# Attention and routed LoRA layer on eight cores: late modulation rows split three ways, output weights loaded ahead of them, query blocks 0 and 7 moved

## The chip, the cores and the metric

The kernel runs as one program on the 8 cores of a Trainium2 chip (two dies of four). Each core computes 512 of the 2 x 2048 token rows of the output; cores exchange nothing. The metric is the device time of the slowest core in microseconds (us). Engines: TensorE (PE; its weight loads are PEld), VectorE (DVE), ScalarE (ACT), GpSimd (POOL), and SyncE (SP), which issues every DMA from one queue in program order. All engines run their own instruction streams and meet at semaphores.

## The reference, cut to what matters

```python
mod = (_silu(c) @ wmod).reshape(2, 6, 1, -1)          # wmod: 1024 x 6144
sa, ca, ga, sb, cb, gb = (mod[:, i] for i in range(6))
ga = (2 * (ga >= 0) - 1) * jnp.maximum(jnp.abs(ga), 0.25)   # gb likewise
h = _layernorm(x) * (1 + ca) + sa
x = x + ga * attention(h, Wq, Wk, Wv, Wo)             # 32 heads, 8 key/value heads of 32, rotary, causal
h = _layernorm(x) * (1 + cb) + sb
x = x + gb * (h @ W.T + b + routed_lora(h))           # one of four ranks per row
```

x is 2 x 2048 x 1024, Wq and Wo 1024 x 1024, Wk and Wv 1024 x 256. The modulation has 6 x 1024 values per batch entry, in 48 blocks of 128. Blocks of sa and ca (16) are needed for the first normalised rows; ga and gb (16, the gates) and sb and cb (16) only behind attention.

## The kernel before

**Modulation.** A block is one VectorE instruction: 128 rows of the transposed wmod, 1024 values each, multiplied with silu(c) and summed (line 1070). The 16 blocks of sa and ca are the lead (`modulation`, loads of 1 MB for two blocks). The other 32 are the late rows (`late_block`): each is a load of 512 KB into one of three buffers and one block, placed inside attention.

**First stage (to about 219 us).** Every core computes keys and values for all 2048 rows of its batch entry in four chunks of 512 rows: load x, mean and variance (L1094 to L1102), normalise (L1107), transpose on TensorE (L1418), scale and shift on ScalarE (L870, L871), split into a high and a low part on GpSimd (L721), then key blocks (L1448) and value tiles (L1464). Keys are rotated on VectorE (`rotate`, four instructions) and stored to memory as high and low parts. GpSimd copies the core's own columns of each chunk (`own_part`, L738). From them come the 8 query blocks (L1448 again, 24 matmuls each), for which the weights Wq are split in high and low parts on ScalarE (L887) and VectorE (L1113) or GpSimd. Query block 0 stands between chunk 3's value tiles 0 and 1, blocks 1 and 2 behind the chunk, and blocks 3 to 7 in quarters between the first rounds of maxima. Queries are rotated, stored, and loaded again in the order of heads.

**Attention.** 8 groups (one key/value head each) of 40 steps. A step is one score product of up to 512 columns (L1507) and one exponential (L1002). Beside it run, for the group that follows, 40 rounds of maxima: a product on TensorE (L1481) into one of four banks, and a maximum over it on VectorE (L1191). Eight steps before a group starts its maxima are complete, turned (L1491), split (L1207, L1209) and laid into the queries as two shift rows by a DMA (L576). Products with the values (L1521) and denominators (L1532) follow the steps; GpSimd adds tiles in pairs for the latter (L825), eight pair sums per group: the first waits for step 7, the fourth for step 27. Four reciprocals (L1224) of the group before stand at steps 9, 11, 13 and 15. Late rows stand at steps 8, 13, 18, 23 (and 28 in groups 0 to 3) of groups 0 to 6.

**Last group.** It has no maxima. At its start VectorE finishes the gates (`final_gates`, eight tiny instructions, L1178 to L1181), SyncE stores them in a scratch of memory (L652), loads the first three of eight pieces of the output weights (L665), then the adapter and router weights (L671 to L673), then further pieces as buffers come free. VectorE splits six pieces (L1234, L1242); TensorE multiplies the first with the finished groups at step 12 (L1555). Behind attention come the rest of Wo, the second normalisation, W and the adapters.

The order is written out in the program: tables of steps (`LATE_IN`, `EARLY_PIECES`, `WO_STEP`) and straight lists on every engine. SyncE's order is the order of its code:

```python
for j in range(sum(LATE_IN[:g]), sum(LATE_IN[:g + 1])):
    if j + LATE_BUFS < LATE:
        load_late(j + LATE_BUFS)
```

## Time and profile before

| what | value |
|---|---|
| time, median of 3 runs | 711.82 us (711.28 to 714.24) |
| profiled execution, its own time | 714.27 us |
| its span (first to last instruction), core 5, the slowest | 712.5 us |
| spans of the eight cores | 698.8 to 712.5 us |
| mean granted clock, cores 0 to 7 | 0.927 0.920 0.913 0.926 0.900 0.901 0.922 0.906 |
| PE / DVE / ACT / POOL busy | 87% / 67% / 39% / 42% of the span |
| chain that ended last | PE 59%, DVE 20%, DMA 14%, ACT 2%, POOL 2% |
| DMA | 79.07 MB, mean 111 GB/s |

The chain is followed back from the last instruction, at each step to what released it. The granted clock is a share of TensorE's full 2.4 GHz; 0.50 is its lower level, 1.2 GHz. A busy share is an average over stages with different limits, so the rows below are taken from single stages. A wait in square brackets is idle time of the engine just before the instruction, with what ended it.

### The profile page before, as it was taken

The page shows a single profiled execution, that of the slowest core. Times are in us where ns is not written, and L with a number is a line of the kernel's source. Part 1 is how long each engine was busy: PE and PEld are TensorE (multiplying, and loading weights), DVE is VectorE, ACT ScalarE, POOL GpSimd, SP SyncE. Part 2 cuts the span into 40 slices and gives each one's busy share as a digit, 9 for nine tenths or more (in the row PEclk, how much of TensorE's full clock was granted, in tenths as well). Part 3 has the DMA queues.
Part 4 walks back from the last instruction along what each step waited for, and adds up shares of the span by engine and source line. Part 5 has one row for each costly group of instructions (what it writes and reads, how often), then busy time and mean ns, then how long its engine had stood idle before and what let it go on. Part 6 is the DMA issues. An engine that isn't in the chain of part 4 may idle for free.

```text
span 712.5 us, 9868 instructions; the slowest of 8 cores (698.8 to 712.5 us)
## 1 busy us (share of the span) xinstructions
PE 619.0 (87%) x3884; PEld 394.2 (55%) x3884; DVE 476.7 (67%) x760; ACT 277.4 (39%) x513; POOL 299.2 (42%) x170
## 2 busy tenths in 40 slices
PE   2359999997998899899998999999994499959997
PEld 2249799895674354353543535435341256848785
DVE  5796955354885988879878797876980541557342
ACT  1336373522003445354554544535453034252310
POOL 1148564638323444434745447443472063332000
PEclk8579999998998899797998999979797599988999
DMA  8997233278813315242252422520005622740011
GB/s 247 320 282 250 89 112 121 65 217 209 164 61 138 129 61 119 88 101 79 90 119 89 100 80 64 117 89 2 30 2 23 149 81 70 229 131 1 30 43 47
DMA packets 82018, 79.07 MB, mean 111 GB/s; under 512 B 57202, under 2 KB 63730, under 8 KB 81204
## 3 DMA queue, kind: packets, MB, share of 16 engines
q1 hardware_dynamic: 81972, 78.44, 39.9%
q8 instruction: 31, 0.51, 0.3%
q14 instruction: 15, 0.12, 0.0%
HBM read 67.79 MB, written 10.50 MB: 110 GB/s over the span
## 4 chain that ended last, share of the span: by engine, by line
PE 59%; DVE 20%; DMA 14%; ACT 2%; POOL 2%; issue 1%; SPq 1%; DVEq 0%; ACTq 0%; POOLq 0%
PE ps L1507 11%; PE ps L1521 9%; PE ps L1481 9%; PE ps L1669 8%; PE ps L1448 7%; DVE stage_l L1070 6%; DVE maxp L1191 4%; PE ps L1464 4%; PE ps L1532 4%; DMA stage_g<-in_wT 4%; DMA stage_g<-in_wo 3%; DMA wv_raw<-in_wv 3%; PE ps L1555 2%; DVE rden L1224 2%; DMA q_scratch<-qhl 2%; PE ps L1418 2%
## 5 line engine op out<-in xcount | busy, mean ns | idle before, releaser
L1002 ACT ACTIVATE probs<-ps 128x512 f32<-128x512 f32 (+1 forms) x320 | 164.0, 533 | 204.8 <-PE ps L1507 114.3
L825 POOL TENSOR_TENSOR probs<-probs,probs 128x1920 f32<-128x1920 f32 (+3 forms) x64 | 151.7, 2375 | 179.8 <-ACT probs L1002 171.2
L1191 DVE TENSOR_REDUCE maxp<-ps 128x1 f32<-128x512 f32 (+2 forms) x320 | 180.4, 599 | 65.0 <-PE ps L1481 45.6
L1481 PE MATMUL ps<-kst,qst 96*128 96x512 f32 (+2 forms) x320 | 134.3, 437 | 21.7 <-DVE maxp L1191 16.8
L1507 PE MATMUL ps<-qst,kst 98*128 98x512 f32 (+1 forms) x320 | 145.8, 462 | 4.7 <-ACT probs L1002 3.2
L1507 PEld LDWEIGHTS ps<-qst,kst 98*128 98x128 f32 x320 | 65.5, 206 | 87.5 <-ACT probs L1002 43.0
L1521 PE MATMUL ps<-probs,v 128*32 128x512 f32 (+15 forms) x1024 | 93.3, 439 | 0.0
L1481 PEld LDWEIGHTS ps<-kst,qst 96*128 96x128 f32 x320 | 67.9, 214 | 33.5 <-DVE maxp L1191 25.2
L1070 DVE CUSTOM_DVE_ANT_0 stage_l<-stage_l,silu_late 128x1024 f32<-128x1024 f32 x32 | 77.5, 2421 | 0.4 <-DMA stage_l<-in_wmodT 0.4
L721 POOL TENSOR_TENSOR hT<-hf,hT 128x512 fp32r<-128x512 f32 x32 | 48.3, 1520 | 48.9 <-ACT hT L871 48.6
L1555 PE MATMUL ps<-wo,ot 128*128 128x512 f32 x192 | 48.6, 410 | 19.6 <-DVE wo L1242 19.6
L1448 PE MATMUL ps<-hT,wk 128*128 128x512 f32 x192 | 50.6, 413 | 2.8 <-DVE xcos L1124 1.7
L1555 PEld LDWEIGHTS ps<-wo,ot 128*128 128x128 f32 x192 | 37.0, 197 | 28.5 <-DVE wo L1242 19.7
L1448 PE MATMUL ps<-hT_own,wq 128*128 128x512 f32 x192 | 49.8, 406 | 0.0
L1669 PE MATMUL ps<-w,hT_g 128*128 128x512 f32 x192 | 49.3, 414 | 0.5 <-DVE hT_g L1342 0.5
L1464 PE MATMUL ps<-wv,hT 128*128 128x256 f32 x384 | 49.3, 285 | 0.0
L1464 PEld LDWEIGHTS ps<-wv,hT 128*128 128x128 f32 x384 | 48.5, 193 | 1.1
L1532 PE MATMUL ps<-probs,ones 128*32 128x64 f32 (+7 forms) x512 | 47.1, 442 | 0.0
L1669 PEld LDWEIGHTS ps<-w,hT_g 128*128 128x128 f32 x192 | 37.0, 197 | 10.1 <-issue 2.3
L1448 PEld LDWEIGHTS ps<-hT,wk 128*128 128x128 f32 x192 | 36.4, 197 | 10.6 <-DVE xcos L1124 2.2
L1448 PEld LDWEIGHTS ps<-hT_own,wq 128*128 128x128 f32 x192 | 36.7, 196 | 7.2
L1521 PEld LDWEIGHTS ps<-probs,v 128*32 128x32 f32 x1024 | 20.8, 111 | 31.0 <-ACT probs L1002 15.5
(126 smaller groups left out, 658.1 us busy)
## 6 DMA issues: line engine op xcount, KB each, us to landing
stage_l<-in_wmodT SPq DMA_DIRECT2D x32, 512.0 KB, 3.3
stage<-in_wmodT SPq DMA_DIRECT2D x8, 1024.0 KB, 19.8
kst<-k_scratch SPq DMA_DIRECT2D x24, 256.0 KB, 5.3
qst<-q_scratch SPq DMA_DIRECT2D x24, 256.0 KB, 4.7
xa<-in_x SPq DMA_DIRECT2D x4, 1024.0 KB, 7.7
k_scratch<-qhl SPq DMA_DIRECT2D x8, 512.0 KB, 3.4
stage_q<-in_wq SPq DMA_DIRECT2D x4, 1024.0 KB, 8.0
q_scratch<-qhl SPq DMA_DIRECT2D x8, 512.0 KB, 2.9
```

Source lines behind the costliest of these rows:

```text
L825: nc.gpsimd.tensor_tensor(both, both, probs[second % PB][:, 2 * j + 1:NT, :, :], ALU.add).then_inc(pair_added, 1)
L1002: nc.scalar.activation(probs[tile % PB][:, u0:u1, :, :].rearrange("p u h r -> p (u h r)"), s_exp[:, n % 2, 0:(u1 - u0) * P], ACT.Exp, scal ...
L1070: nc.vector.tensor_tensor_reduce(w_rows, w_rows, row, 1.0, 1.0 if block_of // KB in (1, 4) else 0.0, ALU.mult, ALU.add, mod[:, block_of:bl ...
L1191: nc.vector.tensor_reduce(maxp[:, g % 2, u, t0 // ROUND_TILES:t0 // ROUND_TILES + 1], s_max[:, r % RING_BUFS, 0:(t1 - t0) * P], AX.X, ALU. ...
L1448: ins = nc.tensor.matmul(acc_of(u), wp, hp, start=(k, ws, hs) == (0, 0, 0), stop=(k, ws) == (KB - 1, 1))
L1464: ins = nc.tensor.matmul(acc_of(u)[:, 0:KV], hT[n % 2][:, hs, k, a * P:(a + 1) * P], wv[:, ws, k, :], start=(k, ws, hs) == (0, 0, 0), stop ...
L1481: ins = nc.tensor.matmul(s_max[:, r % RING_BUFS, 0:(t1 - t0) * P], qst[i][0:3 * D, u, :], kst[i][0:3 * D, t0 * P:t1 * P], start=True, stop ...
L1507: ins = nc.tensor.matmul(s_exp[:, n % 2, 0:(u1 - u0) * P], kst[i][0:3 * D + 2, k * P:(k + 1) * P], qst[i][0:3 * D + 2, u0:u1, :], start=Tr ...
L1521: ins = nc.tensor.matmul(o_ps[h * D:(h + 1) * D, k * QU:TOWN], v[:, k, g * D:(g + 1) * D], probs[tile % PB][:, k:NT, h, :], start=k == 0, ...
L1532: ins = nc.tensor.matmul(den_ps[h * D:(h + 1) * D, 2 * j * QU:TOWN], ones[:, :], probs[tile % PB][:, 2 * j:NT, h, :], start=j == 0, stop=j ...
L1555: ins = nc.tensor.matmul(y1[n][:, c, :], ot[:, o_s, k, n * P:(n + 1) * P], wo[k][:, w_s, c * CH:(c + 1) * CH], start=k == first and (o_s, ...
L1669: ins = nc.tensor.matmul(bank, hT_g[:, n % 2, hs, k, :], wp, start=(j, hs, ws) == (0, 0, 0), stop=c0 is None and (j, hs) == (KB - 1, 1))
```

## The change

- Late rows: of the 32 blocks 12 (`early_block`) go into the first stage, 2 ahead of chunk 0's rotations, 4 ahead of chunk 3's normalisation, 6 behind chunk 2's rotations. They use three buffers where the own columns of chunks 2 and 3 go later, so the copies of these wait for all 12. Groups 1 to 6 keep 2 blocks each (steps 18 and 28), the last group gets 8, group 0 none. The gates' blocks come first now, and sb and cb last.
- The gates are finished and stored in group 3, not in the last one.
- SyncE loads the first three pieces of output weights ahead of the last group's late rows, the fourth behind four of them.
- Lead rows are loaded one block (512 KB) at a time.
- Query block 0 stands directly behind chunk 3's keys, in a bank of its own; its store and load stand ahead of the second half of Wq. Blocks 1 to 6 are the ones in quarters; block 7's quarters stand in steps 1, 3, 5 and 7 of attention, its rotation at step 9.
- TensorE's first products of a row block of chunk 0 stand ahead of chunk 1's transpose, not behind.

```diff
-MOD_ORDER = [i * KB + k for k in range(KB) for i in range(2)] + list(range(2 * KB, NBLK))
-LEAD = KB
-LATE_IN = [LATE // LATE_GROUPS + (g < LATE % LATE_GROUPS) for g in range(LATE_GROUPS)] + [0]
-LATE_FIRST, LATE_STRIDE = 8, 5
+MOD_ORDER = [i * KB + k for k in range(KB) for i in range(2)] + [i * KB + k for i in (2, 5, 3, 4) for k in range(KB)]
+LEAD = 2 * KB
+EARLY_LATE = 12
+LATE_STEPS = [()] + [(18, 28)] * 6 + [(0, 2, 4, 6, 11, 16, 21, 26)]
+GATES_GROUP = 3
...
-EARLY_FROM = 3
-EARLY_TAIL = 7
-SHIFT_FIRST = 5
+EARLY_FROM, EARLY_TO = 1, QB - 1
+EARLY_TAIL = 4
+SHIFT_FIRST = 4
+LAST_Q = [1 + 2 * i for i in range(KB // Q_PIECE)]
+LAST_Q_TURNED, LAST_Q_HIGH = 9, 12
...
+                def load_early(j):
+                    bufs = len(EARLY_HOMES)
+
+                    sp.wait_ge(mod_out, LEAD + j - bufs + 1 if j >= bufs else (8, 8, LEAD)[j])
+                    sp.dma_start(stage_e[j % bufs][:, :], rows_of(LEAD + j)).then_inc(early_in[j % bufs], 16)
...
+                store_keys(0)
+                load_early(3)
+                load_early(4)
+                store_keys(1)
+                load_wq(0)
+                load_wq(1)
+                for j in range(5, 8):
+                    load_early(j)
+                store_keys(2)
+                for j in range(8, EARLY_LATE):
+                    load_early(j)
+                store_keys(3)
...
+                    if g == GATES_GROUP:
+                        sp.wait_ge(mod_final, 2)
...
+                    if g == HKV - 1:
+                        sp.wait_ge(max_scores, LAST_USE[HKV - 1] + 1)
+                        for i in range(F_STAGE):
+                            load_piece_g(i)
+                    late = [j + len(LATE_HOMES) for j in range(LATE_BEFORE[g], LATE_BEFORE[g + 1]) if j + len(LATE_HOMES) < LATE]
+                    for j in late[:4]:
+                        load_late(j)
+                    if g == HKV - 1:
+                        load_piece_g(F_STAGE)
+                        for j in late[4:]:
+                            load_late(j)
...
-                        pool.wait_ge(mod_out, BLK_PER_PIECE * LEAD)
+                        pool.wait_ge(mod_out, LEAD + EARLY_LATE)
...
+                for j in range(2, 6):
+                    early_block(j)
                 norm(3)
                 for u, i, _ in rot_units(2):
                     rotate(2, u, i)
+                for j in range(6, EARLY_LATE):
+                    early_block(j)
...
-                    if n == LATE_GROUPS * NS:
+                    if n == GATES_GROUP * NS:
                         final_gates()
```

SyncE's queue at the start of the last group; qst is the queries' tile that takes the shift rows, stage_g a buffer for a piece of output weights, stage_l one for late rows. Before:

```order
L576 DMA qst_95<-shift_row 1x16x128 [waits max_taken]
L576 DMA qst_95<-shift_row 1x16x128
L652 DMA gates_scratch<-mod 128x8x1 [waits mod_final]
L652 DMA gates_scratch<-mod 128x8x1
L665 DMA stage_g_124<-in_wo 128x1024 [waits max_scores]
L665 DMA stage_g_125<-in_wo 128x1024
L665 DMA stage_g_126<-in_wo 128x1024
L671 DMA extra<-in_aT 128x8x64
L672 DMA extra<-in_gate_wT 128x8x4
```

The same place in the changed kernel:

```order
L606 DMA qst_105<-shift_row 1x16x128 [waits max_taken]
L606 DMA qst_105<-shift_row 1x16x128
L689 DMA stage_g_134<-in_wo 128x1024 [waits max_scores]
L689 DMA stage_g_135<-in_wo 128x1024
L689 DMA stage_g_136<-in_wo 128x1024
L554 DMA stage_l_119<-in_wmodT 128x1024 [waits mod_out]
L554 DMA stage_l_120<-in_wmodT 128x1024 [waits mod_out]
L554 DMA stage_l_121<-in_wmodT 128x1024 [waits mod_out]
L554 DMA stage_l_119<-in_wmodT 128x1024 [waits mod_out]
L689 DMA stage_g_134<-in_wo 128x1024 [waits wo_lo]
L554 DMA stage_l_120<-in_wmodT 128x1024 [waits mod_out]
L724 DMA extra<-in_aT 128x8x64
```

The gates' store is gone from here, and five late rows stand between the pieces of output weights.

VectorE in group 1, from behind its shift; maxp takes the maxima, rden the reciprocals, and ISA is a block. Before:

```order
L1191 TENSOR_REDUCE maxp<-ps 128x1 x16
L1070 ISA stage_l_109,mod<-stage_l_109,silu_late 128x1024
L1070 ISA mod 128x1
L1191 TENSOR_REDUCE maxp<-ps 128x1
L1224 RECIPROCAL rden<-den 128x128
L1191 TENSOR_REDUCE maxp<-ps 128x1 x2
L1224 RECIPROCAL rden<-den 128x128
L1191 TENSOR_REDUCE maxp<-ps 128x1
L1224 RECIPROCAL rden<-den 128x128
L1070 ISA stage_l_110,mod<-stage_l_110,silu_late 128x1024
L1070 ISA mod 128x1
```

In the changed kernel:

```order
L1258 TENSOR_REDUCE maxp<-ps 128x1 x17
L1291 RECIPROCAL rden<-den 128x128
L1258 TENSOR_REDUCE maxp<-ps 128x1 x2
L1291 RECIPROCAL rden<-den 128x128
L1258 TENSOR_REDUCE maxp<-ps 128x1
L1291 RECIPROCAL rden<-den 128x128
L1258 TENSOR_REDUCE maxp<-ps 128x1 x2
L1291 RECIPROCAL rden<-den 128x128
L1258 TENSOR_REDUCE maxp<-ps 128x1 x3
L1125 ISA stage_l_119,mod<-stage_l_119,silu_late 128x1024
L1125 ISA mod 128x1
```

No block stands among the reciprocals any more; the first comes three maxima behind them.

VectorE ahead of chunk 3's normalisation (xa holds its rows). Before:

```order
L1094 BN_STATS stats<-xa_61 128x6 x4
L1094 BN_STATS stats<-xa_62 128x6 x4
L1100 BN_AGGR mv<-stats 128x2 x4
L1102 TENSOR_SCALAR var<-mv 128x4
L1107 TENSOR_SCALAR xa_61<-xa_61,mv,rstd 128x1024 x2
L1107 TENSOR_SCALAR xa_62<-xa_62,mv,rstd 128x1024 x2
```

In the changed kernel:

```order
L1162 TENSOR_SCALAR var<-mv 128x4
L1125 ISA stage_e_87,mod<-stage_e_87,silu 128x1024
L1125 ISA mod 128x1
L1125 ISA stage_e_85,mod<-stage_e_85,silu 128x1024
L1125 ISA mod 128x1
L1125 ISA stage_e_86,mod<-stage_e_86,silu 128x1024
L1125 ISA mod 128x1
L1125 ISA stage_e_87,mod<-stage_e_87,silu 128x1024
L1125 ISA mod 128x1
L1167 TENSOR_SCALAR xa_61<-xa_61,mv,rstd 128x1024 x2
L1167 TENSOR_SCALAR xa_62<-xa_62,mv,rstd 128x1024 x2
```

Four blocks, with a wait for a load each, now stand between variance and normalisation.

## Rows read from the trace of the kernel before

**Rows 1.** Timeline, 524 to 600 us: start, duration, engine, line, operation, tiles.

```profile
528.79 0.61 DVE L1178 TENSOR_SCALAR e_c<-mod 128x8 f32<-128x8 f32 x1
...
534.58 0.17 DVE L1181 SCALAR_TENSOR_TENSOR mod<-e_c,c_t 128x8 f32<-128x8 f32 x1
...
534.78 1.01 SPq L652 DMA_DIRECT2D gates_scratch<-mod  x2
...
535.83 1.52 SPq L665 DMA_DIRECT2D stage_g<-in_wo  x3
...
559.49 0.69 DVE L1234 CAST wo<-stage_g 128x1024 fp32r<-128x1024 f32 x1 [24.73 <-DMA stage_g<-in_wo]
...
562.17 5.49 PE L1555 MATMUL ps<-wo,ot 128*128 128x512 f32 x12 [19.60 <-DVE wo L1242]
...
572.07 3.02 PE L1555 MATMUL ps<-wo,ot 128*128 128x512 f32 x12
...
599.56 0.38 SPq L683 DMA_DIRECT2D v<-in_x_own  x1
```

**Rows 2.** Windows: stretch, length, busy PE, PEld, DVE, ACT, POOL, clock, DMA share, GB/s.

```profile
545.00:550.00 5.00, 0.00 (x0) 0.00 (x0) 0.00 (x0) 0.00 (x0) 0.00 (x0) 0.50 0.77 34
```

**Rows 3.** Timeline of POOL, pair sums in attention.

```profile
230.19 4.29 POOL L825 TENSOR_TENSOR probs<-probs,probs 128x1920 f32<-128x1920 f32 x1 [6.98 <-ACT probs L1002]
...
390.05 2.65 POOL L825 TENSOR_TENSOR probs<-probs,probs 128x1152 f32<-128x1152 f32 x1 [2.40 <-ACT probs L1002]
...
410.12 4.30 POOL L825 TENSOR_TENSOR probs<-probs,probs 128x1920 f32<-128x1920 f32 x1 [6.06 <-ACT probs L1002]
...
452.22 4.30 POOL L825 TENSOR_TENSOR probs<-probs,probs 128x1920 f32<-128x1920 f32 x1 [6.06 <-ACT probs L1002]
...
522.51 2.64 POOL L825 TENSOR_TENSOR probs<-probs,probs 128x1152 f32<-128x1152 f32 x1
...
539.47 4.26 POOL L825 TENSOR_TENSOR probs<-probs,probs 128x1920 f32<-128x1920 f32 x1 [5.15 <-ACT probs L1002]
```

**Rows 4.** Windows of 4 us in group 3.

```profile
376.00:380.00 4.00, 2.05 (x12) 0.97 (x12) 4.00 (x8) 1.77 (x3) 0.00 (x0) 1.00 0.42 131
...
380.00:384.00 4.00, 4.00 (x19) 1.89 (x18) 3.56 (x8) 1.42 (x3) 1.74 (x1) 0.56 0.34 124
...
392.00:396.00 4.00, 4.00 (x35) 2.10 (x31) 3.97 (x8) 2.47 (x5) 1.04 (x2) 1.00 0.29 78
```

**Rows 5.** A block in the timeline, groups by line (364.9:410.1 and whole), line 1070.

```profile
322.00 4.20 DVE L1070 CUSTOM_DVE_ANT_0 stage_l<-stage_l,silu_late 128x1024 f32<-128x1024 f32 x1
...
L1191 DVE TENSOR_REDUCE maxp<-ps 128x1 f32<-128x512 f32 (+3 forms) x41 | 23.0, 594 | 7.5 <-PE ps L1481 6.3 <-PE ps L1485 1.2
...
L1070 DVE CUSTOM_DVE_ANT_0 stage_l<-stage_l,silu_late 128x1024 f32<-128x1024 f32 x5 | 11.7, 2347 | 0.0
...
L1224 DVE RECIPROCAL rden<-den 128x128 f32<-128x128 f32 x4 | 3.7, 935 | 0.0
...
L1070 DVE CUSTOM_DVE_ANT_0 stage<-stage,silu x16: 1212/1220/2306, 18.8 to 61.4; 128x1024 f32<-128x1024 f32 x16
...
L1448 PE MATMUL ps<-hT_own,wq 128*128 128x512 f32 x192 | 49.8, 406 | 0.0
```

**Rows 6.** Timeline of the first stage, and Wq's loads with median us to landing.

```profile
104.14 1.00 SPq L533 DMA_DIRECT2D stage_q<-in_wq  x2
...
106.88 5.51 DVE L1107 TENSOR_SCALAR xa<-xa,mv,rstd 128x1024 f32<-128x1024 f32 x4 [8.07 <-POOL rstd L717]
...
135.53 2.01 ACT L887 ACTIVATE wq<-stage_q 128x1024 fp32r<-128x1024 f32 x2 [3.31 <-POOL hT_own L738]
...
164.35 3.89 SPq L564 DMA_DIRECT2D qst<-q_scratch  x3
...
172.61 0.47 PE L1481 MATMUL ps<-kst,qst 96*128 96x128 f32 x1 [4.69 <-DMA qst<-q_scratch]
...
stage_q<-in_wq SPq DMA_DIRECT2D x4, 1024.0 KB, 8.0
```

More of the change, by code:

```diff
@@ L90, in chunk_units @@
     values = [("v", n, a) for a in range(TT)]
-    return [("k", n, m) for m in range(KVB)] + values[:1] + ([("q", CHUNKS, 0)] if n == CHUNKS - 1 else []) + values[1:]
+    return [("k", n, m) for m in range(KVB)] + ([("q", CHUNKS, 0)] if n == CHUNKS - 1 else []) + values
 UNITS = [unit for n in range(CHUNKS) for unit in chunk_units(n)] + [("q", CHUNKS, m) for m in range(1, QB)]
@@ L378, in program @@
         wq_in = [sem(f"wq_in{p}") for p in range(WQ_PIECES)]
-        late_in = [sem(f"late_in{b}") for b in range(LATE_BUFS)]
+        early_in = [sem(f"early_in{b}") for b in range(len(EARLY_HOMES))]
+        late_in = [sem(f"late_in{b}") for b in range(len(LATE_HOMES))]
         silu_out = sem("silu_out")
@@ L673, in _ @@
                 sp.dma_start(gate_b[:, :], io["gate_b"].rearrange("(a n) -> a n", a=1).broadcast_to((P, NR))).then_inc(consts_in, 16)
-                for i in range(F_STAGE, KB):
+                for i in range(F_STAGE + 1, KB):
                     load_piece_g(i)
@@ L1139, in _ @@
                 modulation(0)
+                modulation(1)
                 weight_low(WK_SPLIT)
                 weight_low(WV_SPLIT)
-                modulation(1)
+                modulation(2)
+                modulation(3)
                 sums_of(1, 0)
                 variance(1)
-                modulation(2)
+                modulation(4)
+                modulation(5)
                 norm(1)
-                for j in range(3, LEAD):
+                for j in range(6, LEAD):
                     modulation(j)
+                early_block(0)
+                early_block(1)
                 for u, i, _ in rot_units(0):
@@ L1516, in products @@
                     pe.wait_ge(exp_done, g * NS + LAST_STEP[k] + 1)
-                    if k == 0 and g:
-                        pe.wait_ge(o_read, g)
+                    if k == 0:
+                        if g:
+                            pe.wait_ge(o_read, g)
+                        else:
+                            pe.wait_ge(rot_free, NROT - 1)
                     for h in range(G):
@@ L1528, in denominators @@
                     pe.wait_ge(pair_added, g * PAIRS + j + 1)
-                    if j == 0 and g:
-                        pe.wait_ge(den_read, g)
+                    if j == 0:
+                        if g:
+                            pe.wait_ge(den_read, g)
+                        else:
+                            pe.wait_ge(rot_free, NROT)
                     for h in range(G):
```

207 lines of the change are left out of this document (112 added, 95 removed).

## The prediction

> **What bounds the kernel now.** I read the waits first, then the last group of attention in order of time, then the spacing of the groups, and the first stage last. Times are of the slowest core's profiled execution.
>
> The largest single loss is at the start of the last group [rows 1]. At 534.78 us SyncE stores the two rows of gates to memory, 128x8 single values each, and the first output-weight loads are issued just behind, at 535.83. VectorE has nothing else to do and waits 24.73 us, until 559.49, for the first of them. TensorE, which needs the split piece, stands still for 19.60 us and restarts at 562.17 at the lower clock: twelve matmuls take 5.49 us there and 3.02 us ten us later. In the middle of the hole no engine does anything, yet the DMA engines are busy 0.77 of the time and move only 34 GB/s [rows 2]. So small transfers fill the queue, not the weights. The last product over values ends at 599.56, 60.1 us after the group's first pair sum at 539.47 [rows 1, 3].
>
> The other groups last about 44 us each: from the first pair sum of group 0 (230.19) to that of the last group (539.47) are 309.3 us for seven [rows 3]. The pair sums divide a group: the fourth waits for step 27, the next group's first for step 47, so that stretch is 20 of the 40 steps. It takes 20.07 us (390.05 to 410.12), with TensorE busy all the time at full clock [rows 3, 4]. The other 20 steps take what is left, 22 to 26 us. There VectorE runs a block of modulation of 4.20 us (322.00), because GpSimd's longest pair sum lies beside it [rows 5]; TensorE waits for maxima (busy 2.05 of 4 us at 376:380), and right after that its granted clock is 0.56 of full, near the lower of its two levels, 1.2 GHz [rows 4]. In the whole group maxima are 23.0 us of VectorE and five blocks 11.7 us [rows 5].
>
> **The last group: hole closed.** The gates move to group 3, and the first three output-weight loads go straight behind the last shift rows, with the late rows behind them. The shift rows are issued when VectorE is through with the shift, which in the trace is where it starts on the gates (528.79), so the loads start near 530.5. Three pieces and one late row are 2 MB; Wq pieces of 1 MB needed 8.0 us from issue to landing [rows 6], two of them issued together. So the first piece is there by about 536 and all four by 539, and TensorE's first use, step 292, is where the hole begins, near 542.6. VectorE does late rows 24 to 26 at once, since it has no maxima left, row 27 when it lands, then the pieces. What remains: 60.1 us, less 19.6 of waiting, less 3.5 at the lower clock (5.49 - 3.02 = 2.5 for the first product, 1 for the steps behind it), plus 0.5 for late row 28, which stands between two pieces. That gives 37.5 us, a gain of 22.6. Bounds: the eight blocks cost nothing if they fill VectorE's idle time (gain 23.1), and all of the five that are not at the start cost 4.2 us each with nothing beside them if they fall under pair sums (gain 2). I stay near the first: VectorE is idle from 535 to 559 and again most of the way to the end. The adapter and router loads still stand ahead of pieces 4 to 7, without the gates' store in front of them; piece 4 is needed 16 steps after step 292, 20 us later.
>
> **Groups 0 to 6.** Late rows fall from five or four per group to none in group 0 and two in groups 1 to 6, and the remaining two are at steps 18 and 28, away from the four reciprocals of steps 9 to 15 and from the longest pair sum. The blocks at 4.2 us go. What is then late is TensorE itself: VectorE has 23.0 us of maxima, 3.7 of reciprocals and about 4 of blocks. With 20 steps at 20.07 us, and the first 20 with nearly as many score columns but fewer denominators, a group is 38.5 to 40.1 us; I take 39.5 for groups 1, 2, 4 and 5, together 158. Group 0 has no reciprocals and gets only the rotation of the last query block: 39. Group 6 has no maxima in its last steps; that stretch took 16.96 us (522.51 to 539.47) [rows 3] and stays: 19.5 + 17 = 36.5, plus 0.5. Group 3 gets the gates. They took from 528.79 to 534.75, 5.96 us, on eight tiny instructions beside GpSimd's sums [rows 1], where no maximum was waiting; now eight steps of maxima stand behind them. Four banks of maxima are about 2.4 us of slack; the rest, with some time at the lower clock, I put at 4.5 us: 44. Their store will again hold up what is behind it by some 20 us, but that is late rows for the next group: nothing. Sum: 39 + 158 + 44 + 37 = 278 against 309.3, a gain of 31.3. Bounds: every group at 38.5 and the gates free, 38.5 x 6 + 36 = 267 (gain 42); every group like the fastest of before, 42.1 (410.12 to 452.22), and the gates at 6, gives 39 + 4 x 42.1 + 48 + 39 = 294 (gain 15).
>
> **The first stage.** Here the change adds. Twelve blocks at 1.22 us alone and 2.3 beside GpSimd [rows 5] are 15 to 28 us of VectorE. Two go ahead of the first rotation, for which VectorE waits on TensorE anyway: free, if their loads land. Four go ahead of the normalisation of chunk 3, where it waited 8.07 us for GpSimd's root [rows 6]; but the load of the fourth is issued behind the two Wq loads of 104.14 and lands near 114, so the normalisation moves from 106.9 to 115. Chunk 3's transposes come 3 us after that, and rotations and copies queue behind it on VectorE and ScalarE: I take 1.5 us late on TensorE. Six more go behind chunk 2's rotations, their last load near 136.5, so the last block ends near 138. GpSimd's copy of chunk 2's own columns now waits for that block, and ScalarE's first Wq split waits for the copy, as it already did by 3.31 us at 135.53 [rows 6]. The split then starts near 140, 4.5 us later, and the query block's product, now directly behind chunk 3's keys, waits for it and starts near 142, with all four value tiles behind it: they end some 4 us later than before.
>
> Against that, the block's rotation no longer waits for the values: its store is issued near 157, ahead of the second pair of Wq loads, and with the 8.2 us that its load took before (164.35 to 172.61) the first maxima come at 168.5 instead of 172.6 [rows 6]. From the first maxima to the first pair sum (230.19) were 57.6 us, with five query blocks in them. Now it is blocks 1 to 7 less a quarter of one, done while TensorE waits: 27 quarters against 20, at 6.2 us a block (49.8 us for eight [rows 5]) 10.9 us more. About 5.8 of it I put into gaps: step 0 no longer waits for the last block's rotation on three engines, and its quarters lie between steps 1 and 7, which ran with waits. 168.5 + 57.6 + 10.9 - 5.8 = 231.2, so +1 us. Bounds: -6 (all of the 10.9 in gaps but the few us that the late first stage takes), +9 (nothing of it hidden but 2 us, and chunk 3's keys 3 us later still).
>
> **Sum.** -22.6 - 31.3 + 1 = -52.9. Behind attention nothing in the chain changes. The profiled execution took 714.27 us (span 712.5), which becomes 661.4; it lay 2.45 above the median of the runs, 711.82, so the median becomes 659.
>
> **The rivals.**
> (A) Forecast, 659, its own range 648 to 668.
> (B) The stalls in the groups outlive the blocks: four reciprocals of 0.94 us between maxima are enough to hold TensorE and to bring the clock down. For it: the idle time is among the reciprocals, not only at the block. Against it: seven steps there hold about 5 us of maxima and 3.7 of reciprocals, a backlog the four banks nearly carry. With the groups at 42.1 the gain there is 15: 711.8 - 22.6 - 15 + 1 = 675.
> (C) The hole closes by half: weights, late rows and adapter weights share one queue, and TensorE waits again for a piece, 10 us. For it: five late rows and the adapter loads now stand between pieces 2 and 4. Against: the first three pieces stand ahead of all of these. 659 + 10 = 669.
> (D) The first stage: the chain block, own columns, Wq split, query block is longer, because loads 8 to 11 wait for stores of keys and for one another. 12 us more: 671.
> (E) Slower than before: a denser attention runs at a lower granted clock. Its place is groups 0 to 7, 315 us of TensorE at 1.00. It decides once the mean granted clock there falls under 315 / 369 = 0.85; at 0.80 those 315 us become 394, 79 more: 738. Against it: 392:396 shows 4.00 of 4 us busy at 1.00 [rows 4], on all eight cores in the same program, as in all second halves of groups.
> The Trainium skill (TensorE: Matmul & The Clock Gate, Part 1) says that a die whose cores run dense matmuls together is taken by a peak-current limiter to 13/16 of the clock. By that rule the 315 us would be 388 and the time 732. So far the trace disagrees: in the second half of a group, where all cores run such matmuls, 1.00 was granted.
>
> **How the numbers follow.** A 0.62, B 0.20, C 0.08, D 0.07, E 0.03. The likeliest gives 659. The range: 645 (both gains at their better bound for most of their size, and the front 5 better) to 677 (B with 2 us more). 0.5% is 3.6 us, about what a measurement of this kernel tells from no change. A to D are all faster by far; E is slower; 0.01 is left for a mixture that ends near zero. So faster 0.96, same 0.01, slower 0.03.
>
> **What would show it.** Right: VectorE's wait for an output-weight load under 5 us and TensorE's at its first output product near zero; first pair sums about 39.5 us apart, with no window at the lower clock but in group 3; in group 3 a wait of TensorE for a maximum beside the gates' eight instructions; ScalarE's first Wq split near 140 and the first maxima near 168. Wrong: intervals of 42 us or more with clock 0.5 windows between the reciprocals (B); a wait of several us for output weights after step 297 (C); first maxima after 175 (D); granted clock between the two levels for long stretches with TensorE busy (E).

## The result, and the profile after

The changed kernel takes 668.37 us (median of 4 runs: 666.70, 666.88, 669.86 and 729.0) against 712.52 us for the kernel before beside it; the ratio is 0.937, 95% interval 0.932 to 0.943. In the run of 729.0 us (die 0 at a granted clock of 0.80 to 0.82), in 24 of the 50 executions of the experiments below, and in 5 of the 21 executions of the kernel before beside these (756.01 us, with die 1 at 0.78 to 0.80, is the longest), cores of one or both dies ran slower than elsewhere, and such executions are left out of all ratios and comparisons. The profiled execution took 666.88 us with a span of 663.5 on core 4, the slowest. The forecast was 659, its range 645 to 677.

The page of the changed kernel: busy time with share of the span, the granted clock in 40 slices, and the chain.

```profile
span 663.5 us, 9878 instructions; the slowest of 8 cores (652.9 to 663.5 us)
PE 594.0 (90%) x3884; PEld 386.7 (58%) x3884; DVE 457.4 (69%) x761; ACT 275.3 (41%) x513; POOL 302.0 (46%) x169
...
PEclk9979999989799999999999959999999799979999
...
PE 65%; DMA 14%; DVE 10%; POOL 4%; ACT 3%; issue 2%; SPq 1%; DVEq 0%; ACTq 0%; POOLq 0%
```

TensorE is busy 90% of the span (87% before), and VectorE's share of the chain falls from 20% to 10%. From slice 12 (182 us) to the end of attention the clock falls in two places only, slices 24 and 32: the start of group 4 and the last group.

The pair sums that mark the groups, in the timeline of GpSimd on core 4 of the changed kernel (start, duration; in brackets idle time before it and what ended it):

```profile
234.60 4.32 POOL L878 TENSOR_TENSOR probs<-probs,probs 128x1920 f32<-128x1920 f32 x1 [6.70 <-ACT probs L1055]
273.92 4.31 POOL L878 TENSOR_TENSOR probs<-probs,probs 128x1920 f32<-128x1920 f32 x1 [6.06 <-ACT probs L1055]
...
350.06 4.31 POOL L878 TENSOR_TENSOR probs<-probs,probs 128x1920 f32<-128x1920 f32 x1 [6.06 <-ACT probs L1055]
395.63 4.29 POOL L878 TENSOR_TENSOR probs<-probs,probs 128x1920 f32<-128x1920 f32 x1 [10.26 <-ACT probs L1055]
...
508.28 4.27 POOL L878 TENSOR_TENSOR probs<-probs,probs 128x1920 f32<-128x1920 f32 x1 [3.47 <-ACT probs L1055]
```

From the first to the last are 273.7 us, where [rows 3] had 309.3. The slowest core of one execution is partly chance, so the table gives the mean of all eight cores, read from the same sums and from the issue of the first load of W (stage_g<-in_wT), which waits for the last product over values:

| mean of 8 cores, us | before | after | difference |
|---|---|---|---|
| first pair sum of group 0 | 230.2 | 237.9 | +7.7 |
| from there to the last group's first pair sum | 309.9 | 267.2 | -42.7 |
| from there to W's first load | 56.0 | 44.6 | -11.4 |
| W's first load | 596.2 | 549.6 | -46.6 |

One core shifts about 2 us between the second and third line: before, core 2 has its hole ahead of its first pair sum, with 57.6 us for group 6 and only 42.1 behind it (more on it in the last section).

So the loss at the front was +7.7 where +1 was forecast, the groups gave 42.7 for 31.3, the last group 11.4 for 22.6. Three sizes are off, and in the sum they hide one another.

In the last group, VectorE of core 4 in order of time (its late row 27 is the one with the wait):

```profile
500.98 2.55 DVE L1125 CUSTOM_DVE_ANT_0 stage_l<-stage_l,silu_late 128x1024 f32<-128x1024 f32 x1
...
509.71 3.92 DVE L1125 CUSTOM_DVE_ANT_0 stage_l<-stage_l,silu_late 128x1024 f32<-128x1024 f32 x1 [6.17 <-DMA stage_l<-in_wmodT]
...
513.56 0.68 DVE L1304 CAST wo<-stage_g 128x1024 fp32r<-128x1024 f32 x1
514.17 0.94 DVE L1291 RECIPROCAL rden<-den 128x128 f32<-128x128 f32 x1
515.03 1.16 DVE L1312 TENSOR_TENSOR wo<-stage_g,wo 128x1024 fp32r<-128x1024 f32 x1
```

and the windows of the same stretch (after the window's length: busy time and count of PE, PEld, DVE, ACT, POOL; granted clock, DMA share, GB/s):

```profile
512.00:516.00 4.00, 0.00 (x0) 0.00 (x0) 4.00 (x5) 0.02 (x1) 0.55 (x1) 0.87 0.16 43
516.00:520.00 4.00, 3.76 (x9) 2.99 (x10) 3.97 (x7) 0.00 (x0) 0.00 (x0) 0.50 0.65 194
520.00:524.00 4.00, 4.00 (x24) 1.75 (x22) 3.97 (x6) 1.21 (x3) 0.00 (x0) 0.78 0.91 234
```

The hole of before [rows 1] has shrunk from 19.6 us to 4.9, but it is there: VectorE waits 6.17 us for late row 27, which stands ahead of the first output-weight piece, and TensorE waits for that piece and restarts at the lower clock.

The load is only half of it. The other cores wait 3.1 to 4.8 us for the row, and TensorE stands 4.0 to 4.9 us on all eight, as the wait pushes VectorE's work beside GpSimd's first pair sum. On cores 4 and 6 the block of row 27 takes 3.92 and 4.34 us there, on the six others the conversion of the first piece takes 4.7, where 0.68 is its time in the rows above. VectorE and GpSimd of core 1:

```profile
506.18 1.23 DVE L1125 CUSTOM_DVE_ANT_0 stage_l<-stage_l,silu_late 128x1024 f32<-128x1024 f32 x1 [3.35 <-DMA stage_l<-in_wmodT]
...
507.33 4.74 DVE L1304 CAST wo<-stage_g 128x1024 fp32r<-128x1024 f32 x1
```

```profile
506.65 4.87 POOL L878 TENSOR_TENSOR probs<-probs,probs 128x1920 f32<-128x1920 f32 x1 [2.54 <-ACT probs L1055]
```

### The profile page after: what moved, and what is told of

Its sections match the earlier page's. It is cut to its first block, busy times and chain, and to the rows that moved or that the text cites. A ratio compares the mean times of both kernels' runs of the same rounds, so it can differ in the third digit from the quotient of the medians.

```text
span 663.5 us, 9878 instructions; the slowest of 8 cores (652.9 to 663.5 us)
## 1 busy us (share of the span) xinstructions
PE 594.0 (90%) x3884; PEld 386.7 (58%) x3884; DVE 457.4 (69%) x761; ACT 275.3 (41%) x513; POOL 302.0 (46%) x169
## 4 chain that ended last, share of the span: by engine, by line
PE 65%; DMA 14%; DVE 10%; POOL 4%; ACT 3%; issue 2%; SPq 1%; DVEq 0%; ACTq 0%; POOLq 0%
PE ps L1575 14%; PE ps L1592 11%; PE ps L1549 10%; PE ps L1745 8%; PE ps L1519 8%; PE ps L1606 5%; DMA stage_g<-in_wT 3%; DMA stage_e<-in_wmodT 3%; DMA wv_raw<-in_wv 3%; PE ps L1629 3%; PE ps L1532 2%; POOL hT L774 2%; DMA stage_l<-in_wmodT 1%; DVE swp L1183 1%; PE ps L1553 1%
## 5 line engine op out<-in xcount | busy, mean ns | idle before, releaser
L878 POOL TENSOR_TENSOR probs<-probs,probs 128x1920 f32<-128x1920 f32 (+3 forms) x64 | 155.8, 2439 | 127.6 <-ACT probs L1055 114.5
L1575 PE MATMUL ps<-qst,kst 98*128 98x512 f32 (+1 forms) x320 | 138.3, 439 | 6.5 <-DMA qst<-shift_row 3.3
L1549 PE MATMUL ps<-kst,qst 96*128 96x512 f32 (+2 forms) x320 | 125.0, 408 | 8.3 <-DMA qst<-q_scratch 5.0
L1575 PEld LDWEIGHTS ps<-qst,kst 98*128 98x128 f32 x320 | 61.5, 193 | 81.7 <-ACT probs L1055 54.1
L1592 PE MATMUL ps<-probs,v 128*32 128x512 f32 (+15 forms) x1024 | 86.1, 409 | 0.0
L774 POOL TENSOR_TENSOR hT<-hf,hT 128x512 fp32r<-128x512 f32 x32 | 53.2, 1675 | 45.5 <-ACT hT L926 45.3
L1549 PEld LDWEIGHTS ps<-kst,qst 96*128 96x128 f32 x320 | 63.8, 200 | 12.9 <-DMA qst<-q_scratch 5.4
L1519 PE MATMUL ps<-hT_own,wq 128*128 128x512 f32 x192 | 53.7, 421 | 5.8 <-DVE wq L1173 5.3
L1125 DVE CUSTOM_DVE_ANT_0 stage_l<-stage_l,silu_late 128x1024 f32<-128x1024 f32 x20 | 42.3, 2120 | 6.2 <-DMA stage_l<-in_wmodT 6.2
L1519 PEld LDWEIGHTS ps<-hT_own,wq 128*128 128x128 f32 x192 | 37.8, 204 | 13.8 <-issue 6.4
L1606 PE MATMUL ps<-probs,ones 128*32 128x64 f32 (+7 forms) x512 | 43.8, 417 | 0.1
```

The costliest lines, as they stand in the source:

```text
L774: nc.gpsimd.tensor_tensor(hT[n % 2][:, 1, k, :], hf[:, seq(n, k) % 2, :], f32(hT[n % 2][:, 0, k, :]), ALU.subtract).then_inc(h_lo, 1)
L878: nc.gpsimd.tensor_tensor(both, both, probs[second % PB][:, 2 * j + 1:NT, :, :], ALU.add).then_inc(pair_added, 1)
L1519: ins = nc.tensor.matmul(acc_of(u), wp, hp, start=(k, ws, hs) == (0, 0, 0), stop=(k, ws) == (KB - 1, 1))
L1549: ins = nc.tensor.matmul(s_max[:, r % RING_BUFS, 0:(t1 - t0) * P], qst[i][0:3 * D, u, :], kst[i][0:3 * D, t0 * P:t1 * P], start=True, stop ...
L1575: ins = nc.tensor.matmul(s_exp[:, n % 2, 0:(u1 - u0) * P], kst[i][0:3 * D + 2, k * P:(k + 1) * P], qst[i][0:3 * D + 2, u0:u1, :], start=Tr ...
L1592: ins = nc.tensor.matmul(o_ps[h * D:(h + 1) * D, k * QU:TOWN], v[:, k, g * D:(g + 1) * D], probs[tile % PB][:, k:NT, h, :], start=k == 0, ...
```

## The experiments

They ran in three batches on two chips. The kernel before ran beside them each time (709.7, 715.2 and 710.4 us, medians of the executions compared), and the changed kernel once more in the last batch. "Last group" is the third line of the table above.

**1. The store behind the weights.** The kernel before, the last group's queue alone (the edit in outline):

```diff
-                    if g == HKV - 1:   # the store of the gates
+                for i in range(F_STAGE): load_piece_g(i)
+                (the store of the gates, then the adapter loads)
```

> The kernel before, with one exchange in the last group: the store of the two gate rows is issued behind the first three output-weight loads, not ahead of them. Theory (the 2048 single values of the store fill the queue, and the weights wait behind them): the first piece lands about 6 us after its issue instead of 24, VectorE's wait of 24.7 us for it shrinks under 5, TensorE's 19.6 us and the clock behind it come back: 23 us less. The store then stands ahead of the fourth piece, which is needed some 15 steps later: a new wait of 5 to 8 us there. Together 15 to 23 us less, ratio 0.968 to 0.979. Rival (the pieces are late because they are issued late, or because all eight cores load weights at once): the wait stays near 20 us and the time within 3 us of before.

Measured: 700.54, 698.73 and 700.49 us, ratio 0.983 (0.973 to 0.994). The groups stay as before (307.9 us), the last group falls from 56.0 to 42.8 in the mean. On core 5, VectorE's waits for output weights in this group, and TensorE's for the split piece (us in total, times, longest):

```profile
DVE wo L1233 <- DMA stage_g<-in_wo: 13.2, 2, 7.0
...
PE ps L1554 <- DVE wo L1241: 3.7, 1, 3.7
```

One wait of 24.73 us became two, of 7.0 and 6.2, and TensorE lost 3.7 us instead of 19.6. From issue to landing the first piece needs 11.7 us instead of some 24, where the theory had 6. The theory holds for the cause; the gain, some 12 us, lies below its 15, but the interval leaves 4 to 19 us open. The loads were also issued 5.7 us sooner (530.14 on this core, 535.83 before), as they no longer wait for the gates; that part of the rival is true, and is less than half of the 13.2 us that this group gained. An exchange of two places in one queue brings as much in this group as all edits of the changed kernel together (11.4 us).

**2. Same blocks, other steps.** The changed kernel with

```diff
-LATE_STEPS = [()] + [(18, 28)] * 6 + [(0, 2, 4, 6, 11, 16, 21, 26)]
+LATE_STEPS = [()] + [(8, 13)] * 6 + [(0, 2, 4, 6, 11, 16, 21, 26)]
```

> The changed kernel with the two late blocks of groups 1 to 6 at steps 8 and 13 instead of 18 and 28; same number of blocks. Theory (where a block stands decides: at steps 8 and 13 it lies beside GpSimd's longest sums and among the four reciprocals, TensorE waits for maxima and comes back at the lower clock): each of the six groups takes 2 to 5 us longer than 38.1, so 12 to 30 us more than the changed kernel, 680 to 698 us. Rival (the number of blocks decides, two are few enough anywhere): 38 to 38.5 us a group, time within 3 us of the changed kernel's 668.

Measured: 699.53, 703.22 and 703.45 us, ratio 0.987 (0.978 to 0.995), some 34 us above the changed kernel and a little beyond the 680 to 698 of the theory. The seven intervals are together 301.9 us instead of 267.2; group 0, which has no block, keeps its 39.3, the others are 40.9 to 45.3 in the mean. Group 3 on core 5, VectorE and then the windows:

```profile
371.15 4.18 DVE L1125 CUSTOM_DVE_ANT_0 stage_l<-stage_l,silu_late 128x1024 f32<-128x1024 f32 x1
...
375.86 0.94 DVE L1291 RECIPROCAL rden<-den 128x128 f32<-128x128 f32 x1
...
377.73 0.94 DVE L1291 RECIPROCAL rden<-den 128x128 f32<-128x128 f32 x1
...
379.98 1.92 DVE L1125 CUSTOM_DVE_ANT_0 stage_l<-stage_l,silu_late 128x1024 f32<-128x1024 f32 x1
```

```profile
374.00:378.00 4.00, 2.87 (x18) 1.08 (x21) 4.00 (x7) 1.63 (x4) 1.16 (x2) 1.00 0.57 105
378.00:382.00 4.00, 3.29 (x22) 1.04 (x14) 4.00 (x6) 1.72 (x3) 2.82 (x1) 1.00 1.09 162
382.00:386.00 4.00, 2.76 (x15) 1.09 (x15) 4.00 (x8) 1.17 (x2) 0.00 (x0) 0.94 0.17 27
386.00:390.00 4.00, 4.00 (x20) 2.15 (x20) 2.31 (x4) 1.69 (x3) 2.70 (x1) 0.50 0.46 45
```

VectorE is busy without a gap for 12 us, TensorE misses some 3 us of that, and only then falls to the clock of 0.50, at which twelve products took 5.49 us instead of 3.02 in [rows 1]. The place decides, not the number: of the 42.7 us that the groups gave, 34.7 go when two blocks a group move by 10 and 15 steps. The number, five or four against two, is left with some 8, and even these lie almost wholly in group 0, which lost its blocks altogether (43.6 us before, 39.3 now), and in group 6 (43.9 before, with core 2's 57.6 in it, and 40.9 now). Groups 1 to 5 together take 221.8 us here with two blocks each at steps 8 and 13, and 222.5 before, with these two and two or three more from step 18 on. Steps 8 and 13 lie both among the reciprocals and beside long pair sums; the run moves the blocks away from neither alone, so it does not part the two.

**3 and 4. The last group.** First late row 27 behind the first piece's high part, then also the first piece's low part ahead of the reciprocals:

```diff
-(0, 2, 4, 6, 11, 16, 21, 26)
+(0, 2, 4, 10, 11, 16, 21, 26)            # both runs
-                        if n == at_step - 3:
+                        if n == at_step - (3 if i else 4):   # second run
                             weight_low_g(i)
```

> The changed kernel with the fourth block of the last group (late row 27) at step 10 instead of 6, that is behind the split of the first output-weight piece. Theory (VectorE waits 6.2 us for row 27's load, ahead of a first piece that is already there, and TensorE's first output product waits with it): the first split starts 5 to 6 us earlier, TensorE's stand of 5 us and its time at the lower clock go: 6 to 9 us less than the changed kernel, 659 to 662. Rival (the four loads share one bandwidth, so the first piece lands no sooner than row 27): the wait only changes its name, under 2 us less.

> As the run with late row 27 behind the first output-weight piece, and in addition the second half of that piece's split moved from step 9 to step 8, ahead of the reciprocals of group 6 on VectorE. Theory (with row 27 moved, the piece's second half waited 4.2 us for a reciprocal that waits for ScalarE's reading of the denominators, and TensorE with it): TensorE does not stop before its first output product, no window at the lower clock in the last group, and from its first pair sum to the load behind the last product over values are 37.5 to 39 us instead of 42.3 in the mean of the cores; 3 to 5 us less than the run without this step. Rival (the pieces land too late, as eight cores load 2 MB each at once): still above 41.

Measured: 662.33 and 659.55 us, ratio 0.929 (0.919 to 0.939), last group 42.3 us in the mean, 2.3 less than the changed kernel; of the time, part is group 3, whose wait differs between executions (38.5 us in the mean here, 40.1 there). With the second edit, on another chip: 667.70 and 670.04, ratio 0.936 (0.932 to 0.939), last group 42.7. The second edit brought nothing, against the theory. Its rival's number (above 41) came, but not for its reason, late pieces. Core 5 shows why:

```profile
515.46 0.94 DVE L1291 RECIPROCAL rden<-den 128x128 f32<-128x128 f32 x1
516.33 1.16 DVE L1125 CUSTOM_DVE_ANT_0 stage_l<-stage_l,silu_late 128x1024 f32<-128x1024 f32 x1
...
518.94 4.62 DVE L1312 TENSOR_TENSOR wo<-stage_g,wo 128x1024 fp32r<-128x1024 f32 x1
```

The first product now came in time, and the wait moved to the second piece, whose split stood behind two blocks and fell beside GpSimd's sum: 3.3 us of TensorE and a restart at 0.57.

**5. Two pieces ahead of all five blocks.**

```diff
-(0, 2, 4, 6, 11, 16, 21, 26)
+(0, 2, 4, 15, 16, 20, 21, 25)            # and the low part as above
```

> The changed kernel with other steps in the last group alone: late rows 27 to 31 at steps 15, 16, 20, 21 and 25, so that the first two output-weight pieces stand ahead of all of them on VectorE, and the first piece's second half at step 8. Theory (with row 27 only behind the first piece, the second piece's split still stood behind two blocks and two reciprocals, its second half took 4.6 us beside GpSimd's sum, and TensorE stood 3.3 us and ran 1.8 us worth at the lower clock): both stalls go, and from the last group's first pair sum to the load behind the last product over values are 38 to 39.5 us instead of 44.6; 5 to 6 us less than the changed kernel. Rival (VectorE has simply too much to do in this group, five blocks and six splits, and the wait moves to a later piece): 41 to 43 us.

Measured: 658.53 and 660.42 us beside 665.85 and 666.02 for the changed kernel on the same chip, 6.5 us less; ratio to before 0.928 (0.920 to 0.935). The last group is 38.3 us on every core. Its windows, core 6:

```profile
512.00:516.00 4.00, 4.00 (x26) 2.33 (x28) 3.97 (x5) 0.83 (x3) 0.71 (x1) 1.00 0.01 4
516.00:520.00 4.00, 4.00 (x25) 1.81 (x22) 4.00 (x5) 1.77 (x4) 3.24 (x1) 1.00 0.63 159
520.00:524.00 4.00, 3.62 (x21) 2.06 (x19) 3.96 (x3) 1.69 (x3) 1.24 (x1) 1.00 1.06 303
```

VectorE is as full as before, but TensorE waits for it only 0.2 us. The theory holds, for this group and for the time. So nearly the 37.5 us forecast for this group were there to be had; the changed kernel's order of steps on VectorE did not allow it.

**6. The gates' store.** First the same lines moved behind the last output-weight load, then the store left in group 3 but cut into pieces of 32 bytes (shortened):

```diff
-sp.dma_start(GATES[gi, :].rearrange("(k p) -> p k", p=P), mod[:, first:first + KB], ...)
+sp.dma_start(GATES[gi, :].rearrange("(p k) -> p k", k=KB), mod[:, first:first + KB], ...)
 # the two products with the gates read gates[...].rearrange("p (q k) -> p k q", k=KB)
```

> The changed kernel with the gates' store moved out of group 3, to behind the last output-weight load; the gates themselves are still computed in group 3. Theory (the store of 2048 single values on each core is what makes the late rows land in 6 to 9 us and the shift rows of group 4 in 5 to 7 us, against 3.3 and 1.8 in every other group): these landings are 3.3 and 1.8 on all cores, group 3 takes 38.1 us on all of them, and the end of attention comes up to 7 us earlier on the core that waited; the load of the gates then stands behind the store and may cost the tail 0 to 5 us. Time of the slowest core 0 to 5 us less. Rival (the slow landings belong to something else near 375 us): they stay.

> The changed kernel with the gates stored eight values at a time: in memory a gate row stands by partition, so the store is 128 pieces of 32 bytes a row instead of 1024 of 4, and the two products with the gates in the last stage read them back in order with a step of 32 bytes. Theory (the number of pieces is what fills the queues, also those of other cores): group 3 is 38.1 us on every core, its late rows land in 3.3 us and the shift rows of group 4 in 1.8 to 2 us, the cores keep the distance they have after the first stage, and the early ones end attention near 545 instead of 550. The slowest core, a late one, gains 0 to 3 us. Rival (bytes in memory written by all cores at once, however cut): the early cores still take 42 to 48 us for group 3.

On core 4 of the changed kernel, the loads behind the store in the stretch 359 to 397 us (count, KB each, median us from issue to landing), and one group later, 397 to 435 us:

```profile
stage_l<-in_wmodT SPq DMA_DIRECT2D x2, 512.0 KB, 8.1
...
qst<-shift_row SPq DMA_DIRECT2D x2, 8.0 KB, 6.7
```

```profile
stage_l<-in_wmodT SPq DMA_DIRECT2D x2, 512.0 KB, 3.3
...
qst<-shift_row SPq DMA_DIRECT2D x2, 8.0 KB, 2.0
```

Without a store in group 3 (core 4, the same stretch):

```profile
stage_l<-in_wmodT SPq DMA_DIRECT2D x2, 512.0 KB, 3.2
...
qst<-shift_row SPq DMA_DIRECT2D x2, 8.0 KB, 1.9
```

Both runs have group 3 at 38.1 us on all eight cores, where the changed kernel had 38.1 to 45.6, and 38.1 to 49.1 in the other runs that kept its store. The theory holds: the store is the cause, and 256 pieces in place of 2048 cure it. All profiled executions agree. In the eight that store single values in group 3 (experiment 2 apart, whose groups are longer anyway), the late rows there land in 3.3 to 10.6 us (median of a core), and in each of the eight some cores take more than 38.3 us for the group. In the three that do not (these two, and the second of experiment 8), the late rows land in 3.1 to 3.6 us and every core takes 38.1. The time does not follow: 669.21, 670.28 and 671.60 us with the store last, ratio 0.942 (0.934 to 0.950) (the last group then takes 47.3 us in the mean, since W's load stands behind the gates' store and load), and 667.97 and 664.10 us with 32-byte pieces, ratio 0.937 (0.929 to 0.945), beside 665.85 and 666.02. The products with the gates read with a step of 32 bytes and grow from 1218 to 2089 ns (four) and from 685 to 1095 ns (eight), together 6.8 us of VectorE in the last stage. And the core that is last is mostly not one that waits: in most executions the cores that came last out of the first stage took about 38.1 us for group 3, and the early ones waited.

The Trainium skill (DMA: Bandwidth & Descriptors, Why small descriptors are slow) gives each packet a fixed overhead and each DMA operation 32 bytes of descriptors to carry. The traces agree that fewer pieces are better (late rows in 3.2 us with 256 pieces, 8.1 with 2048); that the loads and shift rows behind the store pay for it is what these runs add.

**7. The first stage.** Ten early blocks instead of twelve; and apart from it, block 5 behind chunk 2's rotations:

```diff
-EARLY_LATE = 12
-LATE_STEPS = [()] + ...
+EARLY_LATE = 10
+LATE_STEPS = [(24, 30)] + ...
```

```diff
-for j in range(2, 6): early_block(j)     # ahead of norm(3)
+for j in range(2, 5): early_block(j)     # the loop behind chunk 2's rotations starts at 5
```

> The changed kernel with ten early blocks in the first stage instead of twelve; the other two stand at steps 24 and 30 of group 0. Theory (the loads of the last early rows, issued behind the store of chunk 2's keys, hold the copy of GpSimd's own columns, with it ScalarE's first Wq split and the query block): the last early block ends 4 to 6 us earlier, and so does the first pair sum, 232 to 234 us in the mean of the cores instead of 237.9; group 0 keeps its 39.3 us. Rival (something else in the first stage set that time, the values or the query blocks): the first pair sum stays within 1 us.

> The changed kernel with early block 5 behind the rotations of chunk 2, not ahead of the normalisation of chunk 3. Theory (its load lands at 112 to 117 us, behind the first two Wq loads, and VectorE waits for it with the normalisation queued behind): the normalisation starts near 107 and all behind it follows, 5 to 8 us earlier at the first pair sum (230 to 233 instead of 237.9). Rival (the six blocks behind chunk 2's rotations, bound by their own loads, set the time of the query block anyway): 0 to 2 us.

Measured: 667.37, 668.36 and 676.08 us, ratio 0.938 (0.929 to 0.946), with the first pair sum at 235.1 in the mean; and 671.06 and 673.07 us, ratio 0.940 (0.937 to 0.943), first pair sum at 238.5. The waits of the first stage, 90 to 175 us, in the changed kernel (core 4: us in total, times, longest):

```profile
DVE stage_e L1125 <- DMA stage_e<-in_wmodT: 17.0, 3, 11.0
...
ACT wq L942 <- POOL hT_own L791: 8.8, 1, 8.8
```

and with block 5 later (core 2):

```profile
DVE stage_e L1125 <- DMA stage_e<-in_wmodT: 15.2, 4, 12.0
ACT wq L942 <- POOL hT_own L791: 11.6, 1, 11.6
```

Moving block 5 did start the normalisation early (106 to 113 us on the cores, not 113 to 121), but the Wq split began at 143 to 149 us, as in the changed kernel (142 to 150): the rival held. The copy of the own columns waits for the last early block, and the blocks ahead of it for their loads. With two blocks fewer the split began at 139 to 150, and 2.8 us were won at the first pair sum, less than the theory's 4 to 6 and more than the rival's 1. Seven other executions with the changed kernel's first stage gave means of 237.0 to 239.2 us, so 235.1 lies below all of them, by 1.9 us or more. The 2.8 us were lost again in group 3: the early cores waited 8 to 10 us there, and W's first load came at 550.9 us in the mean, against 549.6.

**8. Together.**

> The three former edits together: ten early blocks, block 5 behind chunk 2's rotations, late row 27 and the first split as in the run before. Theory (the first stage and the last group are two separate losses): first pair sum at 226 to 231 us, groups 1 to 5 at 38.1 us, last group 37.5 to 39: 12 to 18 us less than the changed kernel, 651 to 656. Rival (in the first stage another wait takes the place): first pair sum above 234, 659 to 662.

> Ten early blocks, block 5 behind chunk 2's rotations, the last group as in the run with blocks behind the pieces, and the gates stored eight values at a time. Theory (three separate losses of the changed kernel, each with its own cure): first pair sum 234 in the mean, every group 38.1, last group 38 to 39.5, no equalising of the cores in group 3: 8 to 12 us less than the changed kernel on the same chip, 656 to 660. Rival (what attention gains the slowest core loses in the last stage): under 4 us less.

Of the first of the two (experiments 4 and 7) one execution can be compared, 661.25 us: first pair sum 234.1, last group 43.3. That is its rival's forecast, not the theory's 651 to 656. Of the second (experiments 5 and 7, and the 32-byte pieces) it is also one, 656.48 us, 9.5 below the changed kernel on the same chip: first pair sum 232.9, groups 38.1 on every core, last group 38.4, W's first load at 536.5 us in the mean, against 550.3. These are the numbers of its theory.

> The changed kernel as it is, beside the three others on the same chip, so that a few us can be told: 666 to 672 us.

It gave 666.02 and 665.85 us, ratio to before 0.937 (0.929 to 0.944). The 13.8 us that attention gained are 9.5 in the time, as the last stage, with its slower products with the gates, is longer by 3.9 us in the mean and by 6.7 between the two slowest cores. With one execution no interval can be given; that this version beats both kernels is likely, not settled. Experiment 5, the changed kernel with four numbers and one step changed, has two.

## Why the prediction was right, and where its steps were not

- **The hole (forecast -22.6; -14.6 between the two slowest cores, -11.4 in the mean).** The mechanism held (experiment 1). The mis-sized term is "plus 0.5 for late row 28, which stands between two pieces". The row that counted was 27, "when it lands, then the pieces". The loads were not far off: I had all four there by 539, 8.5 us from the first issue, and row 27 landed 8 to 11 us from it. But VectorE was through with rows 24 to 26 some 3 to 6 us sooner, an instruction that waits holds all behind it, and what it held then fell beside GpSimd's first pair sum and took some 3 to 4 us more. The forecast has that price, 4.2 us, only in its bound. Experiment 5 removes both and gets 38.3 us. The hole was also set a little too wide: [rows 1] is one core with 60.1, and the mean of the seven that have their hole behind the first pair sum is 58.0.
- **Groups 1, 2, 4 and 5 (forecast 39.5 each).** 38.1 us, within 0.3 on every core, with TensorE busy nearly all of the time at full clock, as in this window of core 4:

```profile
420.00:424.00 4.00, 4.00 (x41) 2.29 (x40) 3.15 (x8) 1.90 (x4) 4.00 (x3) 1.00 0.11 40
```

The bound "every group at 38.5" was the truth; I had stayed near the middle. Group 0 took 39.3 (39 forecast), group 6 35.3 to 36.2 (37 forecast).
- **Group 3 (forecast 44 for the gates).** 45.6 us on core 4, for another reason, so that the number near 44 is luck; the mean is 40.1. The eight instructions took 1.5 us in place of 5.96, since they met almost no sum of GpSimd (0.45 us of one), and held up no maximum. "Their store will again hold up what is behind it by some 20 us, but that is late rows for the next group: nothing" is the step that failed. The late row's load was slow by 5 us, and the shift rows stand behind it in the same queue. They are what group 4's scores wait for. TensorE of core 4 waits 2.5 us for them, and the other 5 us of the 7.5 are time at the lower clock behind that wait (the product that waits, then one of the windows behind it):

```profile
382.90 0.80 PE L1575 MATMUL ps<-qst,kst 98*128 98x512 f32 x1 [2.50 <-DMA qst<-shift_row]
```

```profile
388.00:392.00 4.00, 4.00 (x19) 1.76 (x16) 1.83 (x4) 1.83 (x4) 0.00 (x0) 0.50 0.26 59
```

- **The first stage (forecast +1; +4.4 between the slowest cores, +7.7 in the mean).** The order of events was as written, and from first maxima to first pair sum the forecast 62.7 us were 60.6 to 62.9. The first maxima came at 171.7 us on core 4 and at 176.3 in the mean, not at 168.5. The mis-sized terms: the last early block ended at 140.3 us and later, for 138, and store and load of the query block took 12 to 15 us from issue to maxima where I had 11.5.
- **Rival B** did not happen, since the place of the blocks was right; experiment 2 shows that the rival was real. **C** came, with 8 of its 10 us between the slowest cores, though at the first piece and not behind the third. **D** came to about half (6.7 of 12 us in the mean), and by its own sign, first maxima after 175, it came on the mean of the cores. **E** is not what the change did: from 400 to 460 us, where TensorE hardly stopped, 1.00 was granted on all eight cores of the profiled execution, so neither the price of E nor that of the 13/16 rule was paid there.
- **The sum.** Forecast -52.9, measured -49.0 between the spans, -47.4 between the two profiled executions (714.27 and 666.88) and -45.6 between 712.52 and the middle one of the three executions compared, 666.88. That it came near is in part luck: the front and the last group cost 18 us more in the mean than forecast, and the groups gave 11 more.

## What to carry to other kernels

An engine that runs in order pays for an instruction by what is queued behind it. Two blocks a group cost nothing that shows at one place (38.1 us a group in each of them) and 5 to 7 us a group at another; so put filler work where the engine has slack, behind what the busiest engine waits for, and count every wait ahead of a piece as the piece's own. Keep stores of single values out of the queue ahead of anything urgent, on all cores, and read a gain on all cores: the slowest core of one execution flatters or hides what an edit did.

## What the hardware showed that I had not expected

**One core's small store seems to slow another core's loads.** The clearest case is core 2 of the kernel before. It issues its shift rows at 528.57, 5.5 us ahead of its own store, with nothing else in its queue; they land after 11.6 us, where those of six other cores need 1.9 to 2.3, and TensorE stands for them. SyncE, then TensorE:

```profile
528.57 4.26 SPq L576 DMA_DIRECT2D qst<-shift_row  x2
534.11 2.45 SPq L652 DMA_DIRECT2D gates_scratch<-mod  x2
```

```profile
544.32 0.79 PE L1507 MATMUL ps<-qst,kst 98*128 98x512 f32 x1 [11.89 <-DMA qst<-shift_row]
```

So its own store cannot have begun this; cores 0, 1 and 3 had issued theirs at 526.6 to 530.1. On core 5, its own store had landed 11.8 us after its issue, by 547.0, yet the weight loads behind it crawled, mostly under 30 GB/s, until 557 us and then ran at 178 to 362. Core 4's store was issued at 539.3 and landed 16.9 us later, at 556.2. In the changed kernel core 4's late row, issued near 372 us, 23 us behind its own store, moved nothing until 378, while cores 1, 3, 5 and 6 had issued their stores at 361 to 364. Each core's times start at its own first instruction, so which core's store meets which load is a hint from timing, beside experiment 6, which took the store away on all cores at once; a store on one core alone was not tried. Why some executions (experiment 5: 38.1 to 38.9 us for group 3) nearly escape it is open. So is what sorts the cores into early and late ones in the first stage, some 7 us apart; in the repeated run they are others than in the first.

**VectorE beside GpSimd.** In experiment 5 on core 6, while GpSimd adds its pair from 516.76 to 521.23:

```profile
514.44 0.95 DVE L1291 RECIPROCAL rden<-den 128x128 f32<-128x128 f32 x1
...
517.53 4.26 DVE L1304 CAST wo<-stage_g 128x1024 fp32r<-128x1024 f32 x1
521.82 1.23 DVE L1312 TENSOR_TENSOR wo<-stage_g,wo 128x1024 fp32r<-128x1024 f32 x1
```

A conversion of 0.69 us takes 4.26, until just past the end of the sum; in experiment 2 a block of 1.16 us takes 4.18. The reciprocal of 377.73 us there lies beside a sum too (377.08 to 380.82) and keeps its 0.94 us. The Trainium skill (GPSIMD Engine Reference, 1. Specifications) says that GpSimd contends with VectorE's instructions that read two SBUF inputs or run in a two-port mode. The block has two such inputs, the reciprocal one, and the trace agrees; that the conversion runs in such a mode no row here shows.
